# Attention of a gated cross-attention and expert kernel: scores of all 16 heads per key block, in four 32-row strips

**Profiler page.** How to read it: one execution, slowest core, us unless ns; L and a number is a source line. 1 busy time by engine, 2 the same in 40 slices (tenths; PEclk the granted TensorE clock), 3 DMA queues, 4 the chain that set the end, 5 groups by cost and what they waited for, 6 DMA issues and landing times.

```text
span 691.3 us, 13135 instructions
## 1 busy us (share of the span) xinstructions
PE 646.8 (94%) x4043; PEld 473.6 (69%) x4044; DVE 314.5 (46%) x579; ACT 334.8 (48%) x1302; POOL 202.4 (29%) x281
## 2 busy tenths in 40 slices
PE   4989999999999999979997999999999999999997
PEld 3444444444444444426895999999999999998996
DVE  1898888999988898885200000000000000000072
ACT  2577777777777777763130433334333333342230
POOL 2334544444444444431673000000000000001771
PEclk9999999999999999998999899999999999999999
DMA  8413921111111110005465455554655545540352
GB/s 214 115 68 136 307 80 45 45 45 45 46 45 46 45 45 22 2 14 186 140 185 205 154 204 167 176 195 160 205 173 167 199 167 190 182 152 30 94 153 66
DMA packets 40299, 84.97 MB, mean 123 GB/s; under 512 B 5365, under 2 KB 26562, under 8 KB 35650
## 3 DMA queue, kind: packets, MB, share of 16 engines
q1 hardware_dynamic: 36384, 76.76, 33.7%
q0 software_dynamic: 3072, 7.34, 3.4%
q10 hardware_dynamic: 802, 0.36, 0.2%
HBM read 67.93 MB, written 16.52 MB: 122 GB/s over the span
## 4 chain that ended last, share of the span: by engine, by line
PE 66%; POOL 9%; DVE 9%; ACT 7%; issue 7%; DMA 3%; POOLq 0%; SPq 0%; ACTq 0%; DVEq 0%
PE bank L612 18%; PE bank L625 17%; PE bank L403 9%; ACT W L684 6%; PE bank L456 6%; DVE work L807 5%; POOL slots_d L1069 4%; POOL W L1075 4%; PE bank L414 4%; PE bank L505 4%; PE bank L498 2%; PE bank L603 1%; DMA W<-in_wkv 1%; PE bank L575 1%; PE bank L442 1%
## 5 line engine op out<-in xcount | busy, mean ns | idle before, releaser
L684 ACT ACTIVATE W<-bank,work 125x112 f32<-125x112 f32 x384 | 130.1, 369 | 13.4 <-DVE work L807 11.6
L612 PE MATMUL bank<-work,W 128*128 128x128 f32 x1120 | 133.2, 278 | 0.0
L612 PEld LDWEIGHTS bank<-work,W 128*128 128x128 f32 x1120 | 130.4, 195 | 0.1
L956 DVE TENSOR_TENSOR work<-bank,b_s 128x256 f32<-128x256 f32 x35 | 14.8, 424 | 246.8 <-PE bank L625 246.8
L625 PE MATMUL bank<-W,work 128*128 x560 | 126.5, 379 | 0.0
L754 ACT ACTIVATE work<-bank,b_s 128x128 f32<-128x128 f32 x280 | 80.0, 368 | 76.3 <-PE bank L612 76.3
L403 PE MATMUL bank<-W 64*125 64x448 f32 x384 | 97.9, 585 | 16.6 <-ACT W L684 16.3
L625 PEld LDWEIGHTS bank<-W,work 128*128 128x128 f32 x560 | 103.8, 190 | 12.7
L1075 POOL DMA_INDIRECT W<-y_d,slot_i x32 | 31.1, 973 | 274.9 <-DMA y_d<-work 265.4
L807 DVE TENSOR_REDUCE work<-bank 125x8 f32<-125x896 f32 x96 | 102.9, 1072 | 12.7 <-PE bank L403 12.2
L684 ACT ACTIVATION_READ_ACCUMULATOR W<-bank,work 125x1 f32 x384 | 85.3, 222 | 0.0
(11 more groups left out here) (105 smaller groups left out, 633.6 us busy)
## 6 DMA issues: line engine op xcount, KB each, us to landing
W<-in_w SPq DMA_DIRECT2D x35, 1024.0 KB, 4.7
W<-in_w SPq DMA_DIRECT2D x32, 256.0 KB, 3.4
W<-in_ctxT SPq DMA_DIRECT2D x16, 375.0 KB, 2.9
slots_d<-W SPq DMA_DIRECT2D x1, 4480.0 KB, 17.8
work<-slots_d SPq DMA_DIRECT2D x35, 128.0 KB, 2.0
y_d<-work SPq DMA_DIRECT2D x35, 128.0 KB, 1.7
WS<-in_ws SPq DMA_DIRECT2D x4, 512.0 KB, 6.2
xall<-in_x SPq DMA_DIRECT2D x4, 448.0 KB, 12.8
```

What stands on the lines that cost most here:

```text
L612: last = mm(Hp[par][:, f // 4, (f % 4) * P:(f % 4 + 1) * P], W1[par][:, c * FF + f * P:c * FF + (f + 1) * P], xT[par][:, c, :], start=(c = ...
L684: last = nc.scalar.activation(prob[ring(s.par, u)][:, hh, :], S[u % 2][:, hh // 4, (hh % 4) * TQ:(hh % 4 + 1) * TQ], ACT.Exp, bias=mx[u % ...
```

**Old kernel.**

| what | value |
|---|---|
| median of 3 runs | 693.54 us (692.83 to 695.02) |
| the profiled execution: its time, its span | 693.38 us, 691.3 us |
| busy over the span: PE, DVE, ACT, POOL | 94%, 46%, 48%, 29% |
| granted TensorE clock, mean | 0.99 |
| PE matmuls of the scores (L403) | x384, 97.9 us busy |
| PE matmuls of the values (L414) | x768, 54.0 us busy |
| ACT exponentials of kind A (L684) | x384, 130.1 us busy |
| DVE maxima (L807) | x96, 102.9 us busy |

**Computes.**

```python
h = layernorm(x)                                  # (16, 112, 256)
q = (h @ Wq + bq)                                 # 16 heads x 16
k, v = split(ctx @ Wkv + bkv)                     # ctx (16, 375, 256)
scores = einsum('bhqd,bhkd->bhqk', q, k) / sqrt(16)
attn = softmax(scores, axis=2)                    # over the QUERIES, not the keys
o = einsum('bhqk,bhkd->bhqd', attn, v) @ Wo + bo
x = x + tanh(g_xattn) * o
u = layernorm(x).reshape(-1, 256)                 # 1792 tokens
routing = softmax(u @ router_w.T + router_b)      # 8 experts, the top 2 kept, renormalised
y = ffn(u, shared) + sum over the top 2 of weight * ffn(u, expert)   # 256 -> 1024 -> gelu -> 256
out = x + tanh(g_ffn) * y
```

**Change tried.** A unit is now one key block with all 16 heads, so there are three a batch. The scores go in four strips of 32 rows by 224 columns (two heads' queries side by side) for each of the two head groups, into all four score banks: one score buffer instead of two. Within the block, strips 0 and 1 (eight heads, HA) are treated as kind A was and strips 2 and 3 as kind B was; the maxima are three instructions instead of one per unit. The sums of the B half are folded once by GpSimd (112 columns to 56) before VectorE reduces them. Three buffers of probabilities with 16 heads each replace four with eight. The order of the work in a step is new on every engine: layer norm and its transposes come one step later, the PSUM banks of K, V, Q and output projections are assigned anew, and the router's logits are computed per batch with the token rows on the partitions, which drops their transposes. The diff, cut to its core:

```diff
-UNITS = G * KT
-KIND = "ABABAB"
+PAIRS = B * KT
+HA = 8
...
-RING = 4
+PRING, VRING = 3, 2
...
-RT = 2
+RT = 4
 HR = HG // RT
 RW = P // RT
+HB = H - HA
...
-        prob = [late.take(KR, HG, TQ) for _ in range(RING)]
+        prob = [late.take(KR, H, TQ) for _ in range(PRING)]
+        half = late.take(KR, HB, TQ // 2)
+        vs = [late.take(KR, H, D) for _ in range(VRING)]
...
-        S = [bank[0:KR, 2 * k:2 * k + 2, 0:4 * TQ] for k in range(2)]
+        S = bank[0:KR, 0:RT, 0:4 * TQ]
...
+        LG = J[2][0:TQ, 0:B * NE]
...
-            def scores(s, u):
-                g, kt, n = u // KT, u % KT, 6 * s.b + u
+            def scores(b, kt):
+                n = KT * b + kt
                 if kt == 0:
-                    pe.wait_ge(qbd_ready, 2 * s.b + g + 1)
-                    pe.wait_ge(k_sb, 2 * s.b + g + 1)
-                if KIND[u - 2] == "A":
-                    wait(pe, exp_done, n - 1)
+                    pe.wait_ge(qbd_ready, G * b + G)
+                    pe.wait_ge(k_sb, G * b + G)
+                wait(pe, expa_done, n)
+                wait(pe, sub_done, n)
+                for g in range(G):
+                    for r in range(RT):
+                        rows = slice(RW * r, RW * (r + 1))
+                        last = mm(S[:, r, g * HR * TQ:(g + 1) * HR * TQ], kT[b % 2][rows, g, kt * KR:(kt + 1) * KR],
+                                  qbd[b % 2][rows, g, :, :], start=True, stop=True, tile_position=(RW * r, 0))
+                last.then_inc(qk_done, 1)
+
+            def values(b, kt):
+                n = KT * b + kt
+                pe.wait_ge(expa_done, n + 1)
+                pe.wait_ge(expb_done, n + 1)
+                pe.wait_ge(vs_ready, n + 1)
+                if kt == 0:
+                    wait(pe, oT_ready, b)
+                for g in range(G):
+                    for j in range(RT):
+                        first = g * HG + j * HR
+                        last = mm(O[32 * j:32 * j + 32, g * HR * TQ:(g + 1) * HR * TQ],
+                                  vs[n % VRING][:, first:first + HR, :].rearrange("k h d -> k (h d)"),
+                                  prob[n % PRING][:, (j * G + g) * HR:(j * G + g + 1) * HR, :], start=(kt == 0 and g == 0), stop=(kt == KT - 1),
+                                  tile_position=(0, 32 * j), skip_group_check=True)
+                last.then_inc(pv_done, 1)
...
+            def turn_xn2(b):
+                pe.wait_ge(xn2_ready, b + 1)
+                pe.wait_ge(xnT_sb, min(b + 5, B))
+                if b + 5 > B:
+                    wait(pe, xn2T_sb, b)
...
+            def project_k(b, g):
+                pe.wait_ge(ctx_in[b % 2], (b // 2 + 1) * 16)
+                if b == 0:
+                    pe.wait_ge(wkv_in, 16)
+                wait(pe, v_sb, 2 * b - 1 + g)
+                for c in range(EC):
+                    last = mm(J[2 - 2 * g][:, 0:TK], wkv_s[:, c, g * P:(g + 1) * P], ctx_s[b % 2][:, c, :],
+                              start=(c == 0), stop=(c == EC - 1))
+                last.then_inc(k_ps, 1)
...
+            def project_o(b):
+                pe.wait_ge(oT_ready, b + 1)
+                if b + 2 < B:
+                    pe.wait_ge(k_sb, G * (b + 2) + G)
                 else:
+                    pe.wait_ge(v_sb, 2 * B)
+                    pe.wait_ge(x2_ready, b)
+                if b == 0:
+                    pe.wait_ge(wo_in, 16)
+                for g in range(G):
+                    last = mm(J[0][0:TQ, 0:E], oT[:, g, :], wo_s[:, g, :], start=(g == 0), stop=(g == G - 1))
+                last.then_inc(op_ps, 1)
...
+            def logits(b):
+                pe.wait_ge(xn2T_sb, b + 1)
+                if b == 0:
+                    pe.wait_ge(router_in, 48)
+                    pe.wait_ge(v_sb, 2 * B - 1)
                 for c in range(EC):
-                    last = mm(at[0:NE, 0:n * TQ], rw_s[:, c, :], xn2T[:, c, first * TQ:(first + n) * TQ],
+                    last = mm(LG[:, b * NE:(b + 1) * NE], xn2T[:, c, b * TQ:(b + 1) * TQ], rw_s[:, c, :],
                               start=(c == 0), stop=(c == EC - 1))
...
+                if has(b):
+                    scores(b, 0)
+                if has(b - 1):
+                    values(b - 1, 1)
+                if has(b):
+                    if b == 0:
+                        pe.wait_ge(k_sb, G)
+                    wait(pe, x2_ready, b - 1)
+                    project_v(b, (2,), J[0])
+                if has(b - 3):
+                    turn_xn2(b - 3)
+                if has(nxt):
+                    project_k(nxt, 0)
+                if b == B:
+                    logits(12)
+                if has(b):
+                    scores(b, 1)
+                if has(b - 1):
+                    values(b - 1, 2)
+                if has(nxt):
+                    project_k(nxt, 1)
+                    project_q(nxt)
                 if b == B - 1:
+                    for k in range(6):
+                        logits(k)
+                if has(b):
+                    scores(b, 2)
+                    values(b, 0)
+                if has(nxt):
+                    pe.wait_ge(k_sb, G * nxt + 1)
+                    project_v(nxt, (0, 1), J[2])
+                if b == B - 1:
+                    for k in range(6, 12):
+                        logits(k)
+                if has(b - 1):
+                    project_o(b - 1)
                 if b == B:
+                    logits(13)
                 if b == B + 1:
+                    logits(14)
+                if has(b + 2):
+                    turn_x(b + 2)
+
+            phase1(step)
+            logits(15).then_inc(lg_ps, 1)
...
+            def exps(b, kt):
+                n = KT * b + kt
+                wait(act, pv_done, n + 1 - PRING)
+                for h in range(HA):
+                    if h % 4 == 0:
+                        act.wait_ge(maxa_done, 2 * n + h // 4 + 1)
+                    last = nc.scalar.activation(prob[n % PRING][:, h, :], S[:, h // 4, (h % 4) * TQ:(h % 4 + 1) * TQ],
+                                                ACT.Exp, bias=mx[n % 2][:, h:h + 1], accum_out=zz[n % 2][:, h:h + 1])
+                last.then_inc(expa_done, 1)
+                act.wait_ge(sub_done, n + 1)
+                nc.scalar.activation(prob[n % PRING][:, HA:H, :], prob[n % PRING][:, HA:H, :], ACT.Exp).then_inc(expb_done, 1)
...
+            def step(b):
+                nxt = b + 1
+                if has(b):
+                    exps(b, 0)
+                if has(b - 3):
+                    copy_xn2T(b - 3)
+                if has(nxt):
+                    copy_kT(nxt, 0)
+                if b == -1:
+                    copy_xnT(0)
+                if has(b):
+                    exps(b, 1)
+                if has(nxt):
+                    copy_kT(nxt, 1)
+                    copy_q(nxt)
+                if has(b):
+                    exps(b, 2)
+                if has(b + 2):
+                    copy_xnT(b + 2)
...
-            def maximum(s, u):
-                dve.wait_ge(qk_done, 6 * s.b + u + 1)
-                nc.vector.tensor_reduce(mx[u % 2].rearrange("k (a h) -> k a h", a=2), S[u % 2].rearrange("k a (h q) -> k a h q", q=TQ),
-                                        AX.X, ALU.max, negate=(KIND[u] == "A")).then_inc(max_done, 1)
-                if KIND[u] == "B":
-                    n = 6 * s.b + u
-                    dve.wait_ge(max_done, n + 1)
-                    wait(dve, pv_done, n + 1 - RING)
-                    nc.vector.tensor_tensor(prob[ring(s.par, u)].rearrange("k (a h) q -> k a h q", a=2), S[u % 2].rearrange("k a (h q) -> k a h q", q=TQ),
-                                            mx[u % 2].rearrange("k (a h) -> k a h", a=2).unsqueeze(3).to_broadcast([KR, 2, 4, TQ]),
-                                            ALU.subtract).then_inc(sub_done, 1)
-
-            def one_over_sum(b, par, u):
-                n = 6 * b + u
-                dve.wait_ge(exp_done, n + 1)
-                if KIND[u] == "B":
-                    nc.vector.tensor_reduce(zz[u % 2], prob[ring(par, u)], AX.X, ALU.add).then_inc(sum_done, 1)
-                    dve.wait_ge(sum_done, split(n + 1))
+            def maximum(b, kt):
+                n = KT * b + kt
+                m = mx[n % 2].rearrange("k (r h) -> k r h", r=RT)
+                heads = S.rearrange("k r (h q) -> k r h q", q=TQ)
+                dve.wait_ge(qk_done, n + 1)
+                for r in range(2):
+                    nc.vector.tensor_reduce(m[:, r, :], heads[:, r, :, :], AX.X, ALU.max, negate=True).then_inc(maxa_done, 1)
+                nc.vector.tensor_reduce(m[:, 2:4, :], heads[:, 2:4, :, :], AX.X, ALU.max).then_inc(maxb_done, 1)
+                dve.wait_ge(maxb_done, n + 1)
+                wait(dve, pv_done, n + 1 - PRING)
+                nc.vector.tensor_tensor(prob[n % PRING][:, HA:H, :].rearrange("k (r h) q -> k r h q", r=2), heads[:, 2:4, :, :],
```

(193 more changed lines are left out.)

319 lines of the change are left out of this document (58 added, 261 removed).

**After the run.** Change in run time: -4.9%.

The changed kernel took 660.22 us (median, 658.81 to 660.49) against 694.16 us for the kernel before in the same measurement: the ratio is 0.951, with a 95% interval of 0.9495 to 0.9525, 33.9 us less. The forecast was 666 us.

What follows compares the result with a forecast made beforehand. It took TensorE (93% busy) and VectorE (91%) to bound the attention stage; a batch going from 18.05 to 16.3 us gives 1.75 x 16 = 28 us less, the rest staying: 666 us, range 652 to 684.

Steps and rivals of the forecast that it cites:

- the pace of a batch: Attention stage: one batch falls from 18.05 us to 16.3 us, giving 1.75 x 16 = 28 us less.
- both loads have to fall: Attention stage: TensorE's work falls from 16.9 to 14.2 us a batch and VectorE's from 16.4 to 14.6 us.
- a block's scores: TensorE: scores in four strips cost 1.05 us a key block, 3.2 us a batch, 2.7 us less.
- half a microsecond less per sum: VectorE: sums read 448 instead of 896 elements, 3 x 0.5 us less.
- the three reciprocals that go: VectorE: three reciprocals less save 0.6 us.
- VectorE's 14.6 us a batch: VectorE's total falls from 16.4 to 14.6 us: shorter sums, fewer reciprocals, 0.3 us added by splitting the maximum.
- GpSimd's 11 us a batch: GpSimd gains three folds of about 1 us and loses half of the query blocking, 11 us in all.
- GpSimd off the path: Attention stage: GpSimd, with 11 us of work in all, stays off the path.
- a cycle of 4.7 us per block: Attention stage: scores restart every 4.7 us per key block, 14.1 us a batch, if nobody is late.
- the lost second score buffer: Attention stage: the second score buffer is lost, so scores restart only every 4.7 us, if nobody is late.
- Start, transition and experts stay: Outside the attention stage: start, transition and experts (from about 310 us) keep their time.
- The feared way to the slower side: Four strips overlap no better than two; scores stay 5.9 us, about 18.8 us a batch, 706 us; slower had chance 0.07.

**Why the prediction was right, and what in it was off.**

The forecast was 666 us (652 to 684) and faster; the kernel took 660.2 us against 694.2, so direction and range held. Two of its terms missed, and partly cancelled: the pace of a batch gave 12 us more than forecast, and the stretch behind the last batch took back 6.5 us that weren't forecast. That the total came within 6 us of the forecast is in part luck.

**The main cause.** In the attention stage a batch fell from 18.05 to 15.39 us, above all because TensorE and VectorE, both nearly full before (93% and 91% busy), got lighter at once: the scores of all 16 heads of a key block take 1.04 us in four strips, as long as eight heads took in two, and VectorE's sum of the second half of the heads takes 0.61 us instead of 1.08, as GpSimd folds it first. With both loads put back in the new kernel (score matmuls issued twice, sums in full on VectorE) it took 683.9 us, 23.7 us more, with 17.08 us a batch. In the attention stage, from the first to the last maximum of a block, the two loads so account for 26.8 of the 40.0 us.

**The rest, 13.2 us of the stage, has no cause of its own shown.** It comes with the new order of the work, the blocks of 16 heads and the fewer reciprocals, and no run takes these apart; over the whole kernel 9.1 us of it are left, as the stretch behind the last maximum was 3.1 us longer there. The old order gives the same picture: with score columns and sums both halved, a batch at full clock took 16.56 us, 1.17 us more than in the changed kernel. Two parts of it can be seen in the traces, though no run prices them alone: the doubled scores (1.79 us a block) put back less than the old ones cost (twice 0.95 to 1.02 us), and the products with the values go in three bursts of 0.96 us a batch, where they took 3.3 us in five bursts before. The forecast had no term for the new order.

**Neither load is the cause alone.** In the old kernel, halving the sums gave nothing (693.2 us against 693.5; 18.05 us a batch, VectorE's waits for TensorE grew from 1.54 to 2.76 us), and halving the columns of the score matmuls gave 14.6 us. In the new one, each load put back alone costs about the same: 16.5 us for the sums, 17.0 us for the doubled scores. The forecast said that both loads have to fall. That held for the sums, which gave nothing until the scores were lighter too; the lighter scores gave something by themselves.

**The costs of single instructions** held: 1.05 us forecast for a block's scores, 1.04 measured; half a microsecond less per sum, 0.47 measured; 0.6 us for the three reciprocals that go, 0.4 measured (six of 0.19 us against three of 0.25); VectorE's 14.6 us a batch, 14.5 measured (37.55 / 40 x 15.39 = 14.4 and 37.92 / 40 x 15.39 = 14.6); GpSimd's 11 us a batch, 11.3 measured from 140 to 180 us. The forecast had GpSimd off the path. That held for the folds, for which nobody waits in the batch read here, but TensorE waited 0.62 and 0.74 us for GpSimd's scaling of V.

**The pace of a batch was mis-sized.** The forecast added lateness to a cycle of 4.7 us per block and took 16.3 us a batch (the steps that it names, 1.05, 0.6 and 2.81 us, add up to 4.46; the rest of the 4.7 is unnamed); it measured 15.39 (blocks of 5.08, 4.84 and 5.47 us). VectorE's other work did overrun the gaps, as forecast, but while it ran TensorE had already written the next scores: only one of the three blocks waits, for 0.4 us. That wait comes down a chain: VectorE's 1/sum, GpSimd's scaling of V, TensorE's products with the values, and then its other work, behind which the scores stand. By the waits of VectorE the lost second score buffer costs at most that 0.4 us; no kernel here had a second one in the new order. The attention stage so gave 12 us more than forecast: 40.0 us between first and last maximum instead of 28.

**"Start, transition and experts stay" was wrong.** Behind the last maximum the kernel got 6.5 us longer (387.0 to 393.5 us). The end of the values' matmuls comes 12.1 us after the last maximum starts (264.12 to 276.23 us), where it was 5.9 us (304.30 to 310.18 us). TensorE's granted clock is 0.58 from 264 to 276 us there; before, it was 1.00 from 304 to 312 us and fell only then, to 0.57 from 312 to 320 us. In the 30 us from the last maximum on TensorE was at half clock for 7 us before and for 20 us after.

Four profiled executions tell the two suspects, the clock and the new last step, partly apart. In the old order with the sums halved, TensorE was at half clock for 14 us there and the stretch behind the last maximum took 388.7 us; with score columns and sums halved it was 14 us and 389.2 us; in the new kernel with both loads put back it was 14 us and 390.1 us; in the changed kernel 20 us and 393.5 us. So with equal time at half clock the new last step costs 0.9 to 1.4 us, and the larger part of the 6.5 us goes along with the longer time at half clock. Whether the low clock is its cause, and what in the new order lowers the clock, isn't shown.

On that stretch stand twelve products of router logits (4.65 us at half clock) ahead of the output projection of the batch before the last. Without them the kernel took 659.6 us, within 1 us of 660.2. That doesn't clear them: the clock fell some 5 us earlier in that run, and the last block's maximum waited 2.9 us for scores that stood behind other logits at half clock.

**The feared way to the slower side** was four strips overlapping no better than two, 706 us. It didn't occur: 1792 columns pass in 1.04 us where 896 took 0.95 to 1.02 us.

**What to carry to other kernels.**

When two engines are both above 90% busy, price a change by taking load from each alone and from both: here the sums alone gave 0 us in the old kernel, and 16.5 us in the new one, where TensorE had been relieved. Then compare what is left with the kernel before: a third of the gain in the attention stage came with the new order, for which the forecast had no term. Splitting a small contraction into four 32-row strips halved the score time even in float32, and giving up the second PSUM buffer for it cost at most 0.4 us a batch, since the engine that reads the scores had other work to do meanwhile. Look at the last step of a software pipeline by itself: here 6.5 of the 40 us that the steady state won were given back, with TensorE at half clock for 20 us instead of 7.

**What the runs showed of the hardware that I had not expected.**

A kernel with less work can be the slower one by way of TensorE's clock. In the old order, halved scores and halved sums together should have been the lightest kernel, and at full clock a batch took 16.56 us; but the granted clock over the stretches from 60 to 260 us was 0.84 to 0.96, a batch with a drop took 19.70 us, and the kernel 696.3 us, against 678.9 us with the scores alone halved (granted clock 1.00 in these stretches). Ahead of the drop, at 178.7 us, TensorE had waited 0.45 and 1.30 us; but the same two waits stand ahead of 162.00 us, one batch earlier, and no drop follows them, so these waits alone don't decide it. By the Trainium skill, page "TensorE: Matmul & The Clock Gate", section "Part 1: The HAM clock gate", TensorE runs at one of two levels, 1.2 and 2.4 GHz; the levels agree with the trace (0.50 against 1.00, and 4.53 us, of which some 3.6 at half clock, against 2.79 us for the same matmuls).

A burst of 32 score records took 1.79 us, not twice the 1.04 us of 16. By an estimate from these two, 0.3 us of a burst (2 x 1.04 - 1.79) overlaps with one that follows at once.
